# Sequence 0 of a fused attention and expert layer: k's product first, k loaded in two parts, probabilities scaled by GpSimd, another order of the fill

### What is the reference?

```python
B, S, D = 16, 512, 128           # sequences, tokens, width; 16 heads of 8
mod = (silu(c) @ wmod).reshape(16, 6, 1, 128);  sa, ca, ga, sb, cb, gb = mod  # ga, gb kept away from 0
h = layernorm(x) * (1 + ca) + sa
q, k, v = h @ wq.T + bq, h @ wk.T + bk, h @ wv.T + bv
attn = softmax(q k^T / sqrt(8) + window_bias)      # |i - j| <= 32
x = x + ga * ((attn v) @ wo.T + bo)
h = layernorm(x) * (1 + cb) + sb
scores = softmax(h @ gate_w.T); top 2 of 8 experts, plus one shared expert
out_e = (silu(xe @ w1[e]) * (xe @ w3[e])) @ w2[e]  # xe = h times its score
x = x + gb * (sum of the experts)
```

### What does the change do?

For sequence 0 alone, ScalarE and VectorE take k's product before q's, and k is stored and loaded first; the first half of k is loaded in two parts of four blocks. The probabilities of sequence 0 are scaled by GpSimd, block by block, with the inverse of the block's sums (`invert_row` on VectorE, `scale_row` on GpSimd); `turn_p` waits for that. `turn_sums`, `copy_sums`, `put_sums` and `get_sums` of sequence 0 are gone, and `scale_o(0)` is a copy. Seven `warm` matmuls ahead of q's product are gone, x of sequence 2 is loaded first, and the lists of the fill, sequences 0 to 4, stand in another order on all engines; `body` and `drain` are as they were.

```diff
+        def landed(h, b):
+            return 112 * b + (48 if h == 0 else 112)
...
+            def part_of_k(first, done):
+                keys = k_scr[0].rearrange("j c (d g) s -> (j c d) g s", g=HG)
+                for role in range(3):
+                    shift = MB * (role - 1)
+                    lo = max(shift, 0) if first else HS // 2 + shift
+                    hi = (HS // 2 if first else HS) + shift
+                    sp.dma_start(k4[0:KROWS, 0, :, role, lo - shift:hi - shift].bitcast(F32),
+                                 keys[:, :, lo:hi]).then_inc(done, 16)
+            def load_k_first():
+                sp.wait_ge(z_in[0], 2)
+                sp.wait_ge(k_scr_w, 48)
+                part_of_k(True, first_in)
+            def load_k_rest():
+                part_of_k(False, half_in[0])
...
             def fill():                                    # SyncE
+                load_x(2)
+                put_k(0, 0)
+                put_kl(0, 0)
                 put_q(0, 0)
                 put_ql(0, 0)
-                put_k(0, 0)
-                put_kl(0, 0)
+                load_k_first()
                 load_q(0, 0, 0)
-                load_k(0, 0, 0)
                 put_rows()
+                load_k_rest()
                 load_bias(0)
                 load_q(0, 1, 0)
                 load_k(0, 1, 0)
-                load_x(2)
...
-                put_sums(0)
-                get_sums(0)
...
+            def scale_row(n):                              # GpSimd
+                pool.wait_ge(rc_d, n + 1)
+                nc.gpsimd.tensor_tensor(p[:, n % PRING], p[:, n % PRING],
+                                        rs[:, n, :].unsqueeze(2).to_broadcast([128, HG, MK]), ALU.mult).then_inc(nm_d, 1)
             def fill():
+                clear_q()
                 spread_var(1, l1, ln1)
+                expand_v(0, 0)
+                expand_v(0, 1)
                 inverse(1, l1, ln1)
                 shift(1, l1, ln1)
-                clear_q()
-                expand_v(0, 0)
-                expand_v(0, 1)
                 add_bias(0)
+                scale_row(0)
                 normal(1, l1, ln1)
+                scale_row(1)
+                scale_row(2)
+                scale_row(3)
+                scale_row(4)
                 add_bias(1)
+                scale_row(5)
...
+                scale_row(15)
                 spread_var(2, l1, ln1)
...
             high_h1(0)                                     # ScalarE
+            high_k(0)
             high_q(0)
-            high_k(0)
...
                 probabilities(0, 15, 0)
-                copy_sums(0)
                 probabilities(1, 0, 1)
...
+            def invert_row(n):                             # VectorE
+                dve.wait_ge(exp_d, n + 1)
+                nc.vector.reciprocal(rs[:, n, :], acc[:, 0, n, :]).then_inc(rc_d, 1)
             def turn_p(b, n):
-                dve.wait_ge(exp_d, NMB * b + n + 1)
+                if seq_is(b, 0):
+                    dve.wait_ge(nm_d, n + 1)
+                else:
+                    dve.wait_ge(exp_d, NMB * b + n + 1)
...
             def scale_o(b):
                 dve.wait_ge(pv_mm, NMB * b + NMB)
-                dve.wait_ge(r_in, 16 * b + 16)
-                if not seq_is(b, 0):
-                    dve.wait_ge(wo_mm, b)
+                if seq_is(b, 0):
+                    nc.vector.tensor_copy(o[:], ps["O"][:]).then_inc(o_d, 1)
+                    return
+                dve.wait_ge(r_in, 16 * b)
+                dve.wait_ge(wo_mm, b)
                 nc.vector.tensor_tensor(o[:], ps["O"][:], rt[:], ALU.mult).then_inc(o_d, 1)
...
             def scores(b, n):                              # TensorE
+                if first and n == HB // 2:
+                    pe.wait_ge(half_in[0], landed(0, 0))
                 if nl == 0:
-                    pe.wait_ge(half_in[h], 112 * b + 112)
+                    if first and h == 0:
+                        pe.wait_ge(first_in, 112)
+                    else:
+                        pe.wait_ge(half_in[h], landed(h, b))
...
-            warm(3)
             pe.wait_ge(s_md, 1)
             flip(0, l1, ln1, "M1")
...
             pe.wait_ge(s_wl, 1)
-            warm(4)
+            pe.wait_ge(l1["hh"], 1)
+            mm(ps["M0"][:], wqh[:, 1, :], hh[:], start=True, stop=False)
+            mm(ps["M0"][:], wql[:, 1, :], hh[:], start=False, stop=False)
+            pe.wait_ge(l1["hl"], 1)
+            mm(ps["M0"][:], wqh[:, 1, :], hl[:], start=False, stop=True).then_inc(k_mm, 1)
             project_q(0)
-            project_k(0)
...
-                warm(8)
+                warm(7)
                 project_v(0)
                 warm(46)
                 scores(0, 0)
```

More of the change, by code:

```diff
@@ L366, in load_q @@
                                  q_scr[par, j].rearrange("c (d g) (n q) -> (c d) g n q", g=HG, q=MB)
-                                 [:, :, HB * h:HB * h + HB]).then_inc(half_in[h], 16)
+                                 [:, :, HB * h:HB * h + HB]).then_inc(half_in[h] if b > 0 or h > 0 else first_in, 16)
             def load_k(b, h, par):
@@ L824, in fill @@
                 expand_v(1, 1)
+                scaled_low(0, 0, 0)
+                spread_var(3, l1, ln1)
+                inverse(3, l1, ln1)
                 route_scores(0)
@@ L1196, in copy_sums @@
             def copy_sums(b):
-                act.wait_ge(rst_mm, b + 1)
-                if not seq_is(b, 0):
-                    act.wait_ge(r_wr, 32 * b)
+                act.wait_ge(rst_mm, b)
+                if b > 1:
+                    act.wait_ge(r_wr, 32 * b - 32)
                 nc.scalar.activation(rst[:].rearrange("c h j q -> c (h j q)"), ps["M1"][0:HB * HG, 0:256],
@@ L1308, in fill @@
                 probabilities(2, 2, 0)
+                high_h1(3)
                 scaled_high(0, 1, 0)
                 probabilities(2, 3, 0)
+                expert(0, 0, 0)
                 probabilities(2, 4, 0)
-                high_h1(3)
+                high_q(3)
                 scaled_high(0, 2, 0)
-                expert(0, 0, 0)
                 probabilities(2, 5, 0)
@@ L1339, in fill @@
                 probabilities(2, 15, 0)
+                expert(0, 6, 0)
                 scaled_high(0, 7, 0)
-                expert(0, 6, 0)
                 scaled_high(0, 8, 0)
                 scaled_high(1, 0, 1)
+                copy_sums(2)
                 probabilities(3, 0, 1)
-                copy_sums(2)
                 expert(0, 7, 1)
@@ L1352, in fill @@
                 probabilities(3, 4, 1)
+                expert(1, 0, 1)
                 high_h1(4)
-                expert(1, 0, 1)
                 scaled_high(1, 2, 1)
@@ L1371, in fill @@
                 router_exp(2)
+                scaled_high(1, 5, 1)
                 expert(1, 4, 1)
-                scaled_high(1, 5, 1)
                 probabilities(3, 12, 1)
                 probabilities(3, 13, 1)
+                expert(1, 5, 0)
                 scaled_high(1, 6, 1)
-                expert(1, 5, 0)
                 router_scores(2)
@@ L1416, in fill @@
                 probabilities(4, 13, 0)
+                expert(2, 5, 1)
                 scaled_high(2, 6, 0)
-                expert(2, 5, 1)
                 router_scores(3)
@@ L1723, in low_k @@
                 dve.wait_ge(k_h, b + 1)
-                if not seq_is(b, 0):
+                if seq_is(b, 0):
+                    dve.wait_ge(s_bq, 1)
+                else:
                     dve.wait_ge(k_scr_w, 48 * b)
@@ L1744, in invert_sums @@
                 dve.wait_ge(exp_d, NMB * b + NMB)
-                if not seq_is(b, 0):
-                    dve.wait_ge(rst_mm, b)
+                if b > 1:
+                    dve.wait_ge(rst_mm, b - 1)
+                else:
+                    dve.wait_ge(nm_d, NMB)
                 nc.vector.reciprocal(rs[:], acc[:, par]).then_inc(rs_d, 1)
+            def invert_row(n):
+                dve.wait_ge(exp_d, n + 1)
+                nc.vector.reciprocal(rs[:, n, :], acc[:, 0, n, :]).then_inc(rc_d, 1)
             def turn_p(b, n):
-                dve.wait_ge(exp_d, NMB * b + n + 1)
+                if seq_is(b, 0):
+                    dve.wait_ge(nm_d, n + 1)
+                else:
+                    dve.wait_ge(exp_d, NMB * b + n + 1)
                 if n >= TRING:
@@ L1917, in fill @@
                 maximum(0, 2)
+                invert_row(0)
+                invert_row(1)
                 maximum(0, 3)
                 turn_p(0, 0)
-                turn_p(0, 1)
                 maximum(0, 4)
                 maximum(0, 5)
+                turn_p(0, 1)
+                invert_row(2)
+                invert_row(3)
+                invert_row(4)
                 low_h1(1)
+                maximum(0, 6)
                 turn_p(0, 2)
                 turn_p(0, 3)
-                maximum(0, 6)
                 turn_p(0, 4)
-                turn_p(0, 5)
+                invert_row(5)
```

(180 more changed lines are left out.)

196 lines of the change are left out of this document (100 added, 96 removed).

### What did one profiled run look like?

How to read it: one execution, slowest core, us unless ns; L and a number is a source line. 1 busy time by engine, 2 the same in 40 slices (tenths; PEclk the granted TensorE clock), 3 DMA queues, 4 the chain that set the end, 5 groups by cost and what they waited for, 6 DMA issues and landing times. The chain is left out here.

```text
span 670.2 us, 19553 instructions
## 1 busy us (share of the span) xinstructions
PE 647.5 (97%) x6152; PEld 565.9 (84%) x6152; DVE 587.4 (88%) x1567; ACT 557.7 (83%) x2459; POOL 567.2 (85%) x668
## 2 busy tenths in 40 slices
PE   7799998999999999999999999999999999999997
PEld 6787887888888898988888888888889898888776
DVE  5566878999999999999999999999999999997775
ACT  5487878989899998989899999989999898896442
POOL 6523468899999999999999999999999998898874
PEclk8899999999999999999999999999999999999999
DMA  5777878787978687877879788888768687725041
GB/s 194 189 201 135 221 209 220 207 209 194 218 189 237 187 218 211 229 214 192 212 182 241 199 206 217 208 226 232 212 188 216 180 235 204 210 40 153 11 150 32
DMA packets 193863, 127.81 MB, mean 191 GB/s; under 512 B 110640, under 2 KB 170720, under 8 KB 193632
## 3 DMA queue, kind: packets, MB, share of 16 engines
q1 hardware_dynamic: 193760, 126.56, 70.9%
HBM read 96.36 MB, written 30.17 MB: 189 GB/s over the span
## 5 line engine op out<-in xcount | busy, mean ns | idle before, releaser
L1191 ACT ACTIVATE p<-ps_s,nmx 128x96 f32<-128x96 f32 x1024 | 332.1, 346 | 32.7 <-DVE nmx L1739 31.5
L1191 ACT ACTIVATION_READ_ACCUMULATOR p<-ps_s,nmx 128x1 f32 x1024 | 217.4, 212 | 0.0
L737 POOL TENSOR_TENSOR xs<-h,sbc 128x512 f32<-128x512 f32 x128 | 166.2, 1306 | 5.8 <-DMA sbc<-s_scr 4.5
L1739 DVE TENSOR_REDUCE nmx<-ps_s 128x4 f32<-128x384 f32 x256 | 136.6, 547 | 32.9 <-PE ps_s L2711 31.6
L743 POOL TENSOR_TENSOR xl<-xs,xh 128x512 fp32r<-128x512 f32 x120 | 154.0, 1286 | 13.2 <-ACT xh L1213 12.2
L2711 PEld LDWEIGHTS ps_s<-k,q 128*128 128x128 f32 x1024 | 141.1, 194 | 26.8 <-DMA k<-k_scr 9.7
L2779 PE MATMUL ps_Y<-w2s,g 128*128 128x128 f32 x1152 | 153.7, 279 | 0.4 <-DVE g L1845 0.4
L2711 PE MATMUL ps_s<-k,q 128*128 128x96 f32 x1024 | 141.7, 271 | 8.8 <-DMA k<-k_scr 7.6
L2779 PEld LDWEIGHTS ps_Y<-w2s,g 128*128 128x128 f32 x1152 | 140.1, 192 | 5.9 <-DVE g L1845 1.3
L1756 DVE STREAM_TRANSPOSE pt<-p 128x384 f32<-128x384 f32 x256 | 135.2, 556 | 1.3 <-issue 0.5
L1836 DVE SCALAR_TENSOR_TENSOR th<-th,ps_A 128x512 f32<-128x512 f32 x136 | 92.0, 676 | 10.0 <-ACT th L1234 8.5
(11 more groups left out here) (140 smaller groups left out, 1016.9 us busy)
## 6 DMA issues: line engine op xcount, KB each, us to landing
sbc<-s_scr SPq DMA_DIRECT2D x64, 512.0 KB, 6.3
k<-k_scr SPq DMA_DIRECT2D x64, 384.0 KB
q<-q_scr SPq DMA_DIRECT2D x128, 96.0 KB
k<-k_scr SPq DMA_DIRECT2D x32, 336.0 KB
q_scr<-qh SPq DMA_DIRECT2D x32, 256.0 KB, 3.0
k_scr<-kh SPq DMA_DIRECT2D x32, 256.0 KB, 3.2
xr<-x SPq DMA_DIRECT2D x16, 256.0 KB, 4.2
q_scr<-ql SPq DMA_DIRECT2D x16, 256.0 KB, 3.5
```

The lines of the kernel that those rows point to most:

```text
L737: nc.gpsimd.tensor_tensor(xs[:, n % 2], h2[:, par], sbc[:, n - 1], ALU.mult).then_inc(xs_d, 1)
L1191: last = nc.scalar.activation(p[:, n % PRING, gg, :], ps_s[:, n % 2, MK * gg:MK * gg + MK], ACT.Exp, bias=nmx[:, n, gg:gg + 1], accum_out= ...
L1739: nc.vector.tensor_reduce(nmx[:, n, :], ps_s[:, n % 2, 0:ACC].rearrange("p (g k) -> p g k", g=HG), AX.X, ALU.max, negate=True).then_inc(mx ...
```

### What were the times without the change?

| | before |
|---|---|
| median of 3 runs | 672.32 us (670.71 to 675.58) |
| profiled execution | 671.88 us, span 670.2 us |
| mean granted TensorE clock | 0.988 |
| PE busy | 647.5 us (97%) |
| VectorE busy | 587.4 us (88%) |
| ScalarE busy | 557.7 us (83%) |
| GpSimd busy | 567.2 us (85%) |
| DMA | 127.81 MB, mean 191 GB/s |

### What was expected?

It took ScalarE to pace sequence 0 and the later stretch to be full, with VectorE and GpSimd at 95% and TensorE at 99%. Sum: 672.3 - 2.5 - 3.0 + 0.5 = 667.3 us; 8 times in 10 between 661.0 and 672.5.

### Faster or slower?

The kernel now needs 1.1% less time.

The changed kernel takes 665.78 us (median of 9 runs, 664.10 to 668.32), against 673.65 us (9 runs, 670.71 to 676.36) for the kernel before in the same comparison: ratio 0.9887, 95% interval 0.9863 to 0.9912, 7.6 us of 673.65. That lies inside the predicted range (661.0 to 672.5, 667.3 the likeliest); the gain is a little over 1%, the class that had been given 0.34.

The account below looks back on a forecast made before the run.

Parts of the forecast that it names:

- the class that had been given 0.34: Whole kernel: faster by over 1%, chance 0.34, beside 0.59 for within 1% and 0.07 for slower by over 1%.
- 2.5 us for the start: Start of sequence 0: of the first scores' 4.2 us wait for k, 2 to 3 us come back; 2.5 entered.
- 3.0 us for a wait of ScalarE: Sequence 0: ScalarE's 3.0 us wait for the turned sums, and the memory trip behind it, go away.
- 0.5 us for added work: Sequence 0: 16 scalings on GpSimd, about 1 us each, and 16 reciprocals on VectorE, 2.9 us in all, cost 0.5 us.
- ScalarE's pace: Sequence 0: ScalarE sets the pace, four exponentials with accumulator reads taking 2.2 us a block, 36 us for 16 blocks.
- A stretch saved in the filling moves the remainder forward: First sequences to the end: the later stretch is full, so time saved early moves the whole remainder forward, nothing else moves.
- that case: GpSimd in sequence 0: scalings wait behind bias additions, up to 7.6 us, stopping turnings and exponentials; 674.4 us, no separate chance.

### Why the prediction came out right in its time, and where its steps were wrong

**The cause.** The gain of 7.6 us needs the earlier start of sequence 0, and the rest of the change keeps it. With all the rest of the change kept and only the start put back as it was, nothing was left (ratio 0.9991 to the kernel before, against 0.9887). The new start alone in the old kernel gave 0.35%, about 2.4 us. The scaling undone, with all the rest kept and the sums of sequence 0 sent through memory again, lost 5.3 us.

The scaling and the new order belong together. In the old order with the new start the output of sequence 0's attention was scaled 39.6 us after the first exponential, and the sums were there in time. The changed kernel has this output after 34.1 us; in its order, with the sums sent through memory, VectorE stood 5.65 us there. About 3 of the 5.65 us, by an estimate, come from where that run put the sums' stores, behind a load of k: from their issue to that of the reading back it took 6.4 us, against 3.4 us in the kernel before.

The losses do not add up to 7.6 us, and they have no one form. With only TensorE's opening put back, a wait of 1.6 us for k between sequences 0 and 1 was followed by TensorE at 1.2 GHz; with the whole start put back, a wait of 1.76 us at the same place was not.

**The time was met in part by luck.** The prediction added 2.5 us for the start and 3.0 us for a wait of ScalarE, took off 0.5 us for added work, and entered the new order of the lists at nothing. The first term was too small, the second was not there to be had, and within sequences 0 and 1 the changed kernel gained 5.0 us beyond its start, of which 1.5 us were gone again by sequence 5. That the sum came to 667.3 us, near the measured 665.78 us, is these errors offsetting each other.

**The start was under-sized.** The prediction gave it 2.5 us, from the 4.2 us wait of the first scores for k. In three profiles with the old start the first exponential came at 33.0 us on average, in three with the new start at 27.8 us: 5.2 us (4.2 or 5.6 us between profiles whose first matmuls took equally long). What it had left out is TensorE's own opening: the product with the bias row, which waits for VectorE's bias column, and three matmuls whose result nobody reads stood before the turning of the normalized x, with four more behind it. So the high part of h came at 11.6 to 13.8 us and not at 10.4 to 11.2 us. That opening put back alone cost 1.8 us at the first exponential, or 2.8 us against a profile whose first matmuls took equally long; loading k's half whole ahead of q cost 2.0 us, or 3.0 us.

**ScalarE's pace was wrong.** The prediction took a block for 4 x (345 + 210) ns = 2.2 us and 36 us for 16 blocks. In the timeline of the kernel before the exponentials of a block start 0.32 us apart, so a block takes 1.3 us:

```profile
31.43 0.34 ACT L1191 ACTIVATE p<-ps_s,nmx 128x96 f32<-128x96 f32 x1 [9.01 <-DVE nmx L1739]
31.66 0.19 ACT L1191 ACTIVATION_READ_ACCUMULATOR p<-ps_s,nmx 128x1 f32 x1
31.76 0.33 ACT L1191 ACTIVATE p<-ps_s,nmx 128x96 f32<-128x96 f32 x1
```

Each exponential overlaps the reads before and after it by 0.1 us, and the mean durations are no sum. The Trainium skill, page "ScalarE: Activation LUTs", section "What ACT_TABLE_LOAD costs", gives an overlap of about 93 ns for back-to-back activations; the trace has a read between two exponentials, and overlaps of that size at both of its ends (0.11 and 0.09 us in these rows). From its first exponential to that of sequence 1, sequence 0 took 29.9 us, less than the 36 us, and 16 blocks at 1.3 us are 21 us of that. ScalarE did not set the pace of sequence 0; starts and waits did.

**The 3.0 us of the turned sums were counted in the wrong place.** The prediction took ScalarE's 3.0 us wait for them as time to be had back. It was hidden, as rows of the kernel before show:

```profile
60.75 0.56 DVE L1739 TENSOR_REDUCE nmx<-ps_s 128x4 f32<-128x384 f32 x1 [2.15 <-PE ps_s L2711]
```

```profile
60.97 0.37 ACT L1201 ACTIVATE rst<-ps_M 32x256 f32<-32x256 f32 x1 [2.95 <-PE ps_M L2744]
61.34 0.34 ACT L1191 ACTIVATE p<-ps_s,nmx 128x96 f32<-128x96 f32 x1
```

The maximum of the next block ended at 61.31 us, because the scores of sequence 1 had waited for k, and the exponential that needs it started at 61.34 us; without the copy of the sums it could have come 0.03 us earlier. Nor did the rest of the trip cost a wait in that kernel: the output was scaled at 70.10 us, about 1.8 us after the sums were back. The trip costs where it comes too late for the scaling of the output: with the sums put back in the changed kernel VectorE stood 5.65 us there, and when their stores were put behind a load of k in the old kernel it stood 2.86 us and the kernel became 0.53% slower. So the prediction counted a wait that did not matter; that the trip's removal counted elsewhere, it did not foresee.

**"A stretch saved in the filling moves the remainder forward" held for the late part only.** In six of the seven other profiles the distance to the kernel before is at the last block within 0.8 us of what it was at sequence 5. The seventh, with the scaling undone, lost 4.8 us in sequence 8, behind a late load of k. Within sequences 0 to 4 the claim does not hold. In the old kernel with the new start 3.2 us saved at the beginning of sequence 1 were gone at that of sequence 2, behind about 10 us of TensorE at 1.2 GHz. In the changed kernel sequence 2 began 8.3 us early and kept 6.8 us. Of what it lost, 1.3 us went between its third and fourth blocks. Another 0.9 us went between its eighth and ninth: the sums of sequence 1, still sent through memory, held VectorE there for 2.2 us, and the clock was 0.68 in the window behind it.

**The added work was as light as said.** Scaling took 0.83 us a block (about 1 us had been said) and 12.9 us in all, the reciprocals 2.1 us (2.9 us); the turnings waited 0.8 us for them. The prediction feared that the scalings would stand behind the additions of the bias rows, which wait for memory, and stop the exponentials. That did not come: GpSimd waited for these rows 3.0 us in all. The time given for that case if the start does not move either, about 679 us, does not follow from its own terms, which make 674.4 + 2.5 = 676.9 us.

**What stays open.** The new order of the lists was not tried alone: neither in the old kernel, nor with the new start and the sums' stores ahead of the load of k. The earlier load of x of sequence 2 was never moved alone either. Part of what the order does shows: of the eight profiles, the three with the old order of sequence 1 ran at a lower clock somewhere between 76 and 92 us, and the five with the new one did not. How much of the 7.6 us that is was not separated.

### What carries over to other kernels?

A saving at the start of a pipeline counts only as far as the next seam allows: undo each part in the changed kernel as well as doing it alone in the old one, since the two gave 7.0 us (0.9991 - 0.9887) and 2.4 us for the same start here. Before a wait is entered in a sum, look whether something else would have held the same engine to the same time; look what else a run changes when it puts a part back, as the sums' stores did behind a load of k; and take the pace of an engine from the distances of its starts in the timeline, not from the sum of its mean durations.

### What did the runs show of the hardware that was not expected?

A wait of 1.6 us for k between two sequences, with TensorE's opening put back, was followed by a window at 0.50 of the clock, and the kernel lost 3.8 us there and in the next blocks beyond its later start. With the whole start put back, a wait of 1.76 us at the same place, in a window with TensorE busy 2.23 of 4 us, was followed by windows at 1.00. A wait of 4 us before the first scores came with about 6 us at the lower clock. The clock also fell in a window where TensorE was busy 3.96 of 4 us, with small matmuls (8 and 64 columns). The Trainium skill, page "TensorE: Matmul & The Clock Gate", section "What's actually happening", says that a gate lets half or all of the pulses through by how busy the array has lately been. The traces agree with its two levels (0.50 and 1.00 here), but busy time in the profile does not tell when it falls.

The opening itself was not steady: eight matmuls of 16 columns took 1.03 or 1.04 us in four executions and 1.86 to 1.89 us in the other four, while the granted clock read 1.00 from 4 to 8 us in all eight. VectorE's bias column came at 8.4 to 9.1 us in the former and at 10.3 to 10.5 us in the latter. In the former the clock then read 0.56 to 0.67 from 8 to 12 us, in the latter 1.00. The new opening does not wait for that column before the turning.
